# Constants built on chip, transfers shared out between two queues, and two sums and two copies moved between engines, in a kernel of linear attention and experts on eight cores

### Which function is being tuned?

```python
mod = (silu(c) @ wmod).reshape(B, 6, 1, -1);  sa, ca, ga, sb, cb, gb = ...
ga, gb = (2 * (g >= 0) - 1) * max(abs(g), 0.25)        # for g = ga, gb
h = layernorm(x) * (1 + ca) + sa
for i in range(12):                                    # 16 heads of 8 columns
    q, k, v = split(h @ Wqkv[i].T + bqkv[i])
    y = (q @ k.T) * 8 ** -0.5 @ v                      # per head, no softmax
    h = y @ Wproj[i].T + bproj[i] + h
x = x + ga * h
h = layernorm(x) * (1 + cb) + sb
scores = softmax(h @ Wg.T)                             # 8 experts, top 2 kept
comb = topk_2(scores) / (their sum + 1e-9)
for e in range(8):
    a, b = split(h @ W1[e].T + b1[e])                  # 256 columns each
    out += ((a * sigmoid(b)) @ Wo.T + bo) * comb[..., e]
x = x + gb * out
```

### What was edited?

The identity, the head mask and the centring matrix are built on chip (GpSimd fills and selects, ScalarE subtracts 1/128) and no longer loaded; `affine_select` keeps an element where an affine function of row and column passes a test and writes 0 elsewhere. Layer 0's weights come in one transfer, followed at once by layer 1's; the rows and columns of biases move to ScalarE's queue, and the ranks for the choice of experts to the end of SyncE's. GpSimd clears two tiles later, and several roundings and subtractions of the experts' weights stand one layer later. At the end VectorE copies the biases of units 12 and 15 earlier, and adds the products of experts 4 and 5, so GpSimd does 10 sums and not 12.

```diff
--- before.py
+++ after.py
...
@@ -53,9 +54,11 @@
     LAST = L - 1
+    SUMMED = tuple(e for e in range(1, E - 1) if e != PAIR - 1)
     WQ, WK, WV, WP = (slice(i * P, (i + 1) * P) for i in range(4))
     WKV, WP_ROWS = slice(P, 3 * P), slice(4 * P, 5 * P)
-    LOW_BY_DVE, LOW_BY_POOL = range(1, E, 2), range(0, E, 2)
+    LOW_BY_DVE, LOW_BY_POOL = (1, 3, 5, 7), (0, 2, 4, 6)
+    HEAD = P // N_HEAD
     BIAS_PARTS = (slice(ROWS_ON_PE, L // 2), slice(L // 2, L))
...
@@ -192,29 +195,23 @@
             sp.dma_start(x_sb[:], x.rearrange("(p t) c -> p t c", p=P)).then_inc(S["x_in"], 16)
-            sp.dma_start(w_sb[:, 0, 0:3 * P], w_layer[0][:, 0:3 * P]).then_inc(S["w_first_in"], 16)
-            sp.wait_ge(S["bias_rows_zeroed"], 1)
-            sp.dma_start(bias_rows[0:1, :], b_kv[0:ROWS_ON_PE].rearrange("(o l) c -> o (l c)", o=1)
-                         ).then_inc(S["bias_rows_in"], 16)
-            sp.dma_start(bcol_sb[:], b_cols).then_inc(S["bcol_in"], 16)
-            sp.dma_start(w_sb[:, 0, 3 * P:5 * P], w_layer[0][:, 3 * P:5 * P]).then_inc(w_in[0], 16)
+            load_layer(0)
             load_layer(1)
-            sp.dma_start(mask_sb[:], consts[:, 2 * P:3 * P + E]).then_inc(S["mask_in"], 16)
-            sp.dma_start(ident_sb[:], consts[:, 0:P]).then_inc(S["ident_in"], 16)
             load_layer(2)
             load_biases(0)
             for layer in range(3, L):
                 load_layer(layer)
                 if layer == 5:
                     sp.dma_start(b1_sel_sb[:], b1_sel).then_inc(S["b1_sel_in"], 16)
+                if layer >= 5:
+                    sp.dma_start(w1_sb[:, layer - 5, :], w1_t[:, layer - 5, :]).then_inc(w1_in[layer - 5], 16)
                 if layer == 6:
                     load_biases(1)
-                if layer >= 5:
-                    sp.dma_start(w1_sb[:, layer - 5, :], w1_t[:, layer - 5, :]).then_inc(w1_in[layer - 5], 16)
                 if layer == 8:
                     sp.dma_start(wmod_sb[:], wmod_rest).then_inc(S["wmod_in"], 16)
             sp.dma_start(w1_sb[:, E - 1, :], w1_t[:, E - 1, :]).then_inc(w1_in[E - 1], 16)
-            for dst, src in ((wg_sb[:], wg_t), (wo_sb[:], wo_t), (bo_sb[:], bo_row.partition_broadcast(P))):
+            for dst, src in ((wg_sb[:], wg_t), (wo_sb[:], wo_t), (bo_sb[:], bo_row.partition_broadcast(P)),
+                             (rank, consts[:, 3 * P:3 * P + E])):
                 sp.dma_start(dst, src).then_inc(S["small_in"], 16)
...
@@ -239,8 +236,18 @@
-            for tile in (f32(b1_parts[:]), f32(sel_r[:])):
-                nc.gpsimd.memset(tile, 0.0).then_inc(S["rows_zeroed"], 1)
+            nc.gpsimd.memset(ident, 1.0).then_inc(S["ones_built"], 1)
+            nc.gpsimd.memset(head_mask, HEAD ** -0.5).then_inc(S["ones_built"], 1)
+            pool.wait_ge(S["ones_built"], 1)
+            nc.gpsimd.affine_select(ident, ident, [[1, P]], ALU.is_equal, 0.0, base=0,
+                                    channel_multiplier=-1).then_inc(S["ident_built"], 1)
+            pool.wait_ge(S["ones_built"], 2)
+            heads = head_mask.rearrange("p (h d) -> p h d", d=HEAD)
+            nc.gpsimd.affine_select(heads, heads, [[-HEAD, N_HEAD], [0, HEAD]], ALU.is_ge, 0.0, base=0,
+                                    channel_multiplier=1).then_inc(S["head_built"], 1)
+            pool.wait_ge(S["head_built"], 1)
+            nc.gpsimd.affine_select(heads, heads, [[HEAD, N_HEAD], [0, HEAD]], ALU.is_ge, 0.0, base=HEAD - 1,
+                                    channel_multiplier=-1).then_inc(S["mask_built"], 1)
...
@@ -269,6 +276,12 @@
+            def low_weights(e):
+
+                pool.wait_ge(S["w1_rounded"], e + 1)
+                nc.gpsimd.tensor_tensor(w1_lo[:, e, :], w1_sb[:, e, :], f32(w1_hi[:, e, :]),
+                                        ALU.subtract).then_inc(S["low_by_pool"], 1)
+
             def bias_tiles(layer):
...
@@ -291,16 +304,17 @@
                 bias_tiles(layer)
-                if layer - 4 in LOW_BY_POOL:
-
-                    e = layer - 4
-                    pool.wait_ge(S["w1_rounded"], e + 1)
-                    nc.gpsimd.tensor_tensor(w1_lo[:, e, :], w1_sb[:, e, :], f32(w1_hi[:, e, :]),
-                                            ALU.subtract).then_inc(S["low_by_pool"], 1)
-            pool.wait_ge(S["b1_sel_in"], 16)
-            pool.wait_ge(S["rows_zeroed"], 2)
-            nc.gpsimd.tensor_copy(sel_r[0:2 * E], sel_raw.rearrange("k (e p) -> k e p", e=E)
-                                  ).then_inc(S["sel_ready"], 1)
+                if layer == 1:
+                    for tile in (f32(b1_parts[:]), f32(sel_r[:])):
+                        nc.gpsimd.memset(tile, 0.0).then_inc(S["rows_zeroed"], 1)
+                if layer == 8:
+                    pool.wait_ge(S["b1_sel_in"], 16)
+                    pool.wait_ge(S["rows_zeroed"], 2)
+                    nc.gpsimd.tensor_copy(sel_r[0:2 * E], sel_raw.rearrange("k (e p) -> k e p", e=E)
+                                          ).then_inc(S["sel_ready"], 1)
+                if layer - 5 in LOW_BY_POOL:
+
+                    low_weights(layer - 5)
             reciprocal_root(var_eps2[:], rstd2[:], "eps2_done", "rstd2_done")
...
@@ -312,18 +326,21 @@
             pool.wait_ge(S["gb_step"], 3)
-            pool.wait_ge(S["small_in"], 48)
+            pool.wait_ge(S["small_in"], 64)
             for j in range(NJ):
                 nc.gpsimd.tensor_tensor(wo_gain[:, j, :], wo_sb[:, j, :], gb_row, ALU.mult).then_inc(S["wo_gain_ready"], 1)
             nc.gpsimd.tensor_tensor(bo_gain[:], bo_sb[:], gb_row, ALU.mult).then_inc(S["wo_gain_ready"], 1)
-            for e in range(1, E - 1):
+            for step, e in enumerate(SUMMED):
                 for t in range(NT):
-                    pool.wait_ge(S["gm_ready"], e * NT + t + 1)
-                    if e > 1:
-                        pool.wait_ge(S["acc_step"], (e - 2) * NT + t + 1)
-                    before = gm[:, 0, t] if e == 1 else acc[:, t]
+                    if e == PAIR:
+                        pool.wait_ge(S["pair_ready"], t + 1)
+                    else:
+                        pool.wait_ge(S["gm_ready"], e * NT + t + 1)
+                    if step > 0:
+                        pool.wait_ge(S["acc_step"], (step - 1) * NT + t + 1)
+                    before = gm[:, 0, t] if step == 0 else acc[:, t]
                     nc.gpsimd.tensor_tensor(acc[:, t], before, gm[:, e, t], ALU.add).then_inc(S["acc_step"], 1)
...
@@ -403,10 +420,9 @@
                 if layer == 0:
-                    pe.wait_ge(S["ident_in"], 16)
+                    pe.wait_ge(S["ident_built"], 1)
                     for dst, part in ((t_bank, FIRST), (u_bank, SECOND)):
                         mm(dst[:, FIRST], ident, tu[:, part], stop=False).then_inc(S["seeded"], 1)
-                    pe.wait_ge(w_in[0], 16)
                     weights_ahead(1)
...
@@ -565,7 +581,10 @@
             act.dma_start(c_mod_sb[:], c_mod).then_inc(S["c_mod_in"], 16)
-            act.dma_start(center[:], consts[:, P:2 * P]).then_inc(S["center_in"], 16)
+            act.wait_ge(S["bias_rows_zeroed"], 1)
+            act.dma_start(bias_rows[0:1, :], b_kv[0:ROWS_ON_PE].rearrange("(o l) c -> o (l c)", o=1)
+                          ).then_inc(S["bias_rows_in"], 16)
+            act.dma_start(bcol_sb[:], b_cols).then_inc(S["bcol_in"], 16)
             act.wait_ge(S["consts_built"], 2)
...
@@ -578,6 +597,8 @@
+            act.wait_ge(S["ident_built"], 1)
+            nc.scalar.activation(center[:], ident, ACT.Copy, bias=-1.0 / P).then_inc(S["centre_built"], 1)
             act.wait_ge(S["mod1_mm"], 1)
...
@@ -585,7 +606,7 @@
                 nc.scalar.activation(zn[:, t, :], xc[:, t, :], ACT.Copy, scale=rstd[:, t:t + 1]).then_inc(S["zn_ready"], 1)
-            act.wait_ge(S["center_in"], 16)
+            act.wait_ge(S["centre_built"], 1)
             act.wait_ge(S["mod1_ready"], 2)
...
@@ -633,16 +654,19 @@
                     copy_lost(1)
-                if layer == 1:
+                if layer == 2:
                     act.wait_ge(S["b1_sel_in"], 16)
                     nc.scalar.activation(b1_hi[:], b1_raw, ACT.Copy).then_inc(S["b1_rounded"], 1)
-                if 2 <= layer < 2 + E:
-
-                    e = layer - 2
+                def round_weights(e):
                     act.wait_ge(w1_in[e], 16)
                     nc.scalar.activation(w1_hi[:, e, :], w1_sb[:, e, :], ACT.Copy).then_inc(S["w1_rounded"], 1)
+
+                if 3 <= layer < 3 + E - 1:
+                    round_weights(layer - 3)
                 if layer + 2 <= LAST:
                     copy_lost(layer + 2)
+                if layer == 3 + E - 2:
+                    round_weights(E - 1)
...
@@ -780,7 +804,7 @@
-            spare_work = {3: bias_parts, 5: lambda: low_weights(1), 7: lambda: low_weights(3),
+            spare_work = {4: bias_parts, 6: lambda: low_weights(1), 8: lambda: low_weights(3),
```

(40 more changed lines are left out.)

### What does the profiler show before the change?

One profiled execution on the slowest core, in us unless ns is written; L12 is line 12 of the kernel. 1 busy time (PEld: TensorE's weight loads), 2 busy tenths in 40 slices (PEclk: granted clock), 3 DMA queues, 4 the chain that ended last, 5 costly groups with the idle time before them and its releaser, 6 DMA issues.

```text
span 73.7 us, 1428 instructions; the slowest of 8 cores (70.2 to 73.7 us)
## 1 busy us (share of the span) xinstructions
PE 66.3 (90%) x439; PEld 58.3 (79%) x439; DVE 43.1 (58%) x160; ACT 36.1 (49%) x113; POOL 40.1 (54%) x75
## 2 busy tenths in 40 slices
PE   4999918999999999999999999979979999978870
PEld 4986707999999999999999999859848888655450
DVE  2062614045447674762965568891846997699960
ACT  1638400425936638475474835604050789974500
POOL 7333760024382993897499199200398049998300
PEclk9999996599999999999999999999999999999998
DMA  0858989999998999997875100000000000000002
GB/s 2 230 101 176 194 201 261 260 306 372 303 296 266 277 304 349 286 298 255 187 181 153 36 0 0 0 0 9 0 0 4 0 0 0 0 0 0 0 0 71
DMA packets 5737, 9.91 MB, mean 134 GB/s; under 512 B 849, under 2 KB 2257, under 8 KB 5730
## 3 DMA queue, kind: packets, MB, share of 16 engines
q1 hardware_dynamic: 5442, 9.63, 47.0%
q10 hardware_dynamic: 288, 0.20, 0.8%
HBM read 9.69 MB, written 0.13 MB: 133 GB/s over the span
## 4 chain that ended last, share of the span: by engine, by line
PE 64%; DMA 10%; DVE 8%; ACT 7%; SPq 4%; issue 3%; POOL 1%; DVEq 0%
PE bank L333 62%; DMA ident_sb<-consts 10%; ACT bank L672 3%; ACT sig L665 3%; DVE gm L882 2%; DVE bank L888 2%; DVE x_bo L947 1%; POOL rstd L240 1%; PE bank L516 1%; DVE x L845 1%; PE bank L553 1%; SPq L202 1%; SPq L188 1%; SPq L200 1%; SPq L195 1%
## 5 line engine op out<-in xcount | busy, mean ns | idle before, releaser
L727 DVE SCALAR_TENSOR_TENSOR k<-bkv_sb,bank 128x128 f32<-128x128 f32 x12 | 3.5, 289 | 12.9 <-PE bank L333 12.8
L284 POOL TENSOR_SCALAR gq_bias<-one_g,bq_left 128x128 f32<-128x128 f32 x9 | 5.4, 604 | 9.5 <-ACT bq_left_mean L611 9.5
L621 ACT ACTIVATE s<-bank 128x128 f32<-128x128 f32 x12 | 3.3, 278 | 12.4 <-PE bank L333 12.4
L333 PE MATMUL bank<-w_sb,tu 128*128 128x128 f32 x48 | 8.1, 285 | 0.1
L287 POOL TENSOR_SCALAR u_bias<-one_g,beta 128x128 f32<-128x128 f32 x10 | 8.0, 795 | 0.0
L882 DVE SCALAR_TENSOR_TENSOR gm<-bank,kept,sig 128x256 f32<-128x256 f32 x16 | 7.2, 478 | 1.3 <-ACT sig L665 1.1
L603 ACT ACTIVATE w_ahead<-bank 128x256 f32<-128x256 f32 x11 | 4.2, 384 | 6.9 <-PE bank L333 6.9
L333 PEld LDWEIGHTS bank<-w_sb,tu 128*128 128x128 f32 x48 | 7.0, 200 | 0.5 <-DVE tu L716 0.2
L665 ACT ACTIVATE sig<-bank 128x256 f32<-128x256 f32 x16 | 6.0, 382 | 2.7 <-PE bank L333 2.7
L333 PE MATMUL bank<-w_sb 128*128 128x256 f32 x22 | 7.3, 419 | 0.0
L333 PE MATMUL bank<-w_hi,h_hi 128*128 128x512 f32 x16 | 6.6, 414 | 0.8 <-DVE bank L888 0.7
(11 more groups left out here) (162 smaller groups left out, 172.9 us busy)
## 6 DMA issues: line engine op xcount, KB each, us to landing
w_sb<-w_layer SPq DMA_DIRECT2D x11, 320.0 KB, 12.0
w_sb<-w_t SPq DMA_DIRECT2D x8, 256.0 KB, 12.6
w_sb<-b_sel SPq DMA_DIRECT2D x1, 1280.0 KB, 13.2
bkv_sb<-b_kv SPq DMA_DIRECT2D x1, 768.0 KB, 13.0
bkv_sb<-b_kv SPq DMA_DIRECT2D x1, 512.0 KB, 10.2
wmod_sb<-wmod_rest SPq DMA_DIRECT2D x1, 256.0 KB, 13.3
w_sb<-w_layer SPq DMA_DIRECT2D x1, 192.0 KB, 3.9
c_mod_sb<-c_mod ACTq DMA_DIRECT2D x1, 128.5 KB, 3.3
```

The source lines that it names most:

```text
L284: nc.gpsimd.tensor_scalar(gq_bias[:, layer, :], one_g[:], bq_left[:, layer:layer + 1], None, ALU.mult).then_inc(S["gq_bias_ready"], 1)
L333: return nc.tensor.matmul(dst, lhs_t, rhs, start=start, stop=stop, skip_group_check=True)
L621: nc.scalar.activation(s[:], s_bank[:, FIRST], ACT.Copy).then_inc(S["s_ready"], 1)
L727: nc.vector.scalar_tensor_tensor(out=k[:], in0=bkv_sb[:, layer, FIRST], scalar=share, in1=k_bank[:, FIRST], op0=ALU.mult, op1=ALU.add).the ...
```

### What were the times without the change?

| | us |
|---|---|
| median of 3 runs | 75.22 |
| lowest and highest | 74.91, 75.86 |
| the profiled execution, its own time | 75.46 |
| its span on the slowest core (5) | 73.7 |
| spans of cores 0 to 7 | 72.3, 72.5, 72.4, 73.5, 72.4, 73.7, 70.2, 73.3 |
| mean granted clock of cores 0 to 7 | 0.994, 0.994, 0.996, 0.971, 1.000, 0.972, 1.000, 1.000 |
| busy on core 5: TensorE, VectorE, ScalarE, GpSimd | 66.3, 43.1, 36.1, 40.1 |

### What was expected?

The prediction took the start as the limit: TensorE idle until the identity lands at 11.36 us, then a layer at clock 0.61. With the end near zero, 75.2 - 2.2 = 73.0 us, range 71.5 to 74.7.

### Did it help?

The kernel now needs 2.0% more time.

The changed kernel takes 76.15 us (median of 18 runs) where the kernel before takes 75.33 beside it (18 runs); the ratio is 1.0197, 95% interval 1.0154 to 1.024. So it is slower by 2.0%, about 1.5 us; the interval leaves no doubt that it is slower, and lies on both sides of 2%. The medians are of all runs while the ratios leave disturbed ones out, which is why the two medians lie only 0.8 us apart, and as the profiled executions of the last two experiments count as disturbed, of their traces only what a disturbance does not touch is read.

What follows compares the result with a forecast made beforehand.

Steps and rivals of the forecast that it cites:

- the price of the end: Closing stretch: earlier bias copies fill VectorE's 0.7 us gap, two sums of some 0.4 us join it; net near zero.
- the gain at the start: Start of the kernel: shorter wait for identity and less low clock, counted as 2.2 us for the slowest core.
- Two sums of some 0.4 us join VectorE and use its gap of 0.7 us, so the end comes out near zero.: End, VectorE: copies fill the gap between 65.74 and 66.44 us, sums priced by a 0.42 us add; net near zero.
- GpSimd has two sums less, but its chain ended before VectorE's already.: End, GpSimd: two sums fewer, but its chain already ended before VectorE's; no size of its own given.
- VectorE's copies of the biases for units 12 and 15, moved up.: End: TensorE waits for these copies; moving them up fills VectorE's 0.7 us gap, within a net near zero.
- The clock.: Layer after the start's idle time, 4.40 us at clock 0.61; closing the gap should remove most, worth up to 1.2 us.
- 1.4 to 1.7 us off the wait for the identity, up to 1.2 us of clock, together 2.2 us for the slowest core.: Start, cores 3 and 5: shorter wait plus restored clock, counted as 2.2 us, not 3, because other cores keep waits.
- The small transfers on ScalarE's queue.: Start: small transfers moved to ScalarE's queue might land late, costing another 0.9 us in the strongest slower case.
- its worst case: Whole kernel: sums stretch VectorE's end by 0.8 us, layers wait for weights and biases, small transfers late 0.9 us; 76.9 us.
- The limit that the prediction named as next: Start, after the identity wait: layer 1's weights, issued ahead of the small transfers, expected near 9.7 to 10 us.

Runs made afterwards that it cites:

- the last two experiments: Changed kernel with old end and bias columns back on SyncE's queue: 74.12 us; changed kernel with only the unit 12 and 15 copies put back late: 76.75 us, ratio 1.0254.

### Why was the prediction wrong?

The prediction had 73.0 us (71.5 to 74.7), 2.2 us faster, all of it from the start, and put the end down as near zero. The kernel came out 2.0% slower. Two steps failed: the price of the end, which is what made it slower, and the gain at the start, which stayed out.

**The main cause is the end.** Two of the twelve sums of gated products moved from GpSimd to VectorE, in the middle of GpSimd's chain. GpSimd then stood idle for 2.10 and 0.36 us until they were done, ended its chain 0.8 us later than before (11.3 us after the choice of experts, not 10.5), and TensorE, which has to turn the sum, waited 1.62 us with nothing to do. Its granted clock then fell, to a mean of 0.65 in the 2 us after the wait. From the choice of experts to the last output the kernel took 15.35 us and not 13.44. With the end put back alone, that stretch took 13.35 us and the kernel ran at 1.0002 of the time before. With only the two sums given back to GpSimd it took 13.06 us and ran at 0.9917 (0.9865 to 0.9968). With the whole change, and matmuls to no purpose in TensorE's gap, the clock stayed at 1.00, the stretch took 14.17 us and the ratio was 1.0101. So of the end the low clock costs 1.2 us (0.5 to 1.4 us over the cores) and the sums on VectorE 1.1 us, or 1.3 us where VectorE's two copies stand late as before the change.

Step by step, as the prediction had them:

- *Two sums of some 0.4 us join VectorE and use its gap of 0.7 us, so the end comes out near zero.* This step failed. The gap was not idle: in it, from 65.65 to 66.31 us, VectorE computed `two`, a product of 128x2 elements. The first sum took 0.42 us, as priced, but the second took 0.71, the products with the output bias (x_bo) 1.23 us where they took 0.84, and the tiny product `share` 0.50 where it took 0.15. The last three read two operands from SBUF and ran beside a GpSimd sum, as the last section shows. VectorE's last product ended 0.5 us later after the choice of experts than before.
- *GpSimd has two sums less, but its chain ended before VectorE's already.* True of the kernel before, and the wrong question. What counted was when the new operand of the chain would be there. The chain of running sums takes its terms in order, and the sum of experts 4 and 5 can't be made before the product of unit 10 is, on an engine that also has a copy and another product to do ahead of it. Before, GpSimd was the one that was behind: its sums ran without a gap until the last, which waited 0.32 us. Now it met its term late twice.
- *VectorE's copies of the biases for units 12 and 15, moved up.* The prediction had them as filling VectorE's gap. They did what they were for: alone they save 0.3 us, and TensorE finishes the last unit 9.0 us after the choice of experts and not 10.3 us after it. But in the change that earlier finish only made TensorE's gap longer.
- *The clock.* The prediction priced a low clock at the start, where it saw one, and did not ask whether the change would open a gap elsewhere. In all 19 executions of the changed kernel whose clocks were kept, the slowest core has a mean clock of 0.977 or less, and it is that core which sets the time. No single core has it always: between one and eight of the eight do, most often two to four, and in each execution the slowest core is one of them. With TensorE kept busy no core of the four executions had it. The eight records of the output product took 1.88 us in the low stretch and 1.13 us with TensorE kept busy. The Trainium skill ("TensorE: Matmul & The Clock Gate", What's actually happening) has the clock at 1.2 or 2.4 GHz by recent activity, and this agrees: the stretch from 70.0 to 71.0 us on core 3 reads 0.50.
- *1.4 to 1.7 us off the wait for the identity, up to 1.2 us of clock, together 2.2 us for the slowest core.* Right in mechanism and size on the core it was read from: core 5 had the second layer's k 2.95 us earlier, and the clock of 0.61 there became 1.00. Wrong as a sum for the slowest core, though it had been cut for other cores' waits: with the start changed alone the median fell from 74.89 to 74.29, and the ratio was 1.0002 (0.996 to 1.0044). Two things were missed. One is that the low clock of the profile is not in every execution. Of the 25 of the kernel before that ran beside these, 14 had a slowest core at a mean clock of 0.977 or less, and took 74.78 to 76.93 us; ten of the other eleven took 74.02 to 74.28. Where it was absent the changed start won nothing: seven of its ten executions were without it and took 74.20 to 74.59 us. (Which stretch was slow is known for the profiled executions alone.) The other is a new limit. On some cores TensorE starts slowly (a 128x512 product at 2.05 us for its two records, where others take 1.10), before and after the change, and those cores reach the second layer's k at 14.0 to 14.9 us whatever has landed. Three of eight had it in the profile before. They stood just behind the cores that waited for the identity, and were the new limit. Their sign, the first write of the state U at 9.3 to 9.6 us on cores 0 to 2, where the others had it at 7.2 to 8.1, was in the trace before and was not looked for.
- *The small transfers on ScalarE's queue.* The prediction named them as late only in its worst case, by 0.9 us. They did come late: GpSimd first used the bias columns at 7.8 to 10.2 us and not at 5.7 to 7.0, which held VectorE's first copy of the state T on core 7 until 12.28 us, and TensorE behind it for 1.9 us. The limit that the prediction named as next, layer 1's weights near 9.7 to 10 us, held TensorE nowhere for more than 0.16 us. Core 7 wrote the second layer's k at 14.55 us, as late as the cores that start slowly. With the columns back on SyncE's queue, and the end as before, they were in use at 5.8 to 7.0 us again, but the median moved only from 74.29 to 74.12, since slow starts set the slowest core. The Trainium skill ("DMA: Bandwidth & Descriptors", Issuing engines are not separate DMA queues) has it that ScalarE's and SyncE's transfers share the same engines, and nothing in the trace speaks against it: with three whole layers issued by 2.6 us, ahead of the columns' landing, another queue brought them no earlier.

The slow starts are a low clock of TensorE until about 10 us, as the last section shows. What stays open is why the full clock comes that late on some cores, which was not tried. The fastest run (72.63 us, end as before, columns back on SyncE's queue) had all eight cores at 70.1 to 70.9 us, where the nine others had one to three at 72.0 to 72.8, so it was very likely one without a slow start.

### What carries over to other kernels?

Before you move an element of a running sum to another engine, ask when the new term will be ready in the order in which the chain takes it. An engine that is behind, and so never waits, loses its lead the moment that it is given less work and a later operand. Whatever frees TensorE earlier ahead of a wait should be priced with the clock that follows: here a gap of 1.6 us cost as much in clock (1.2 us) as the later sums cost by themselves (1.1 us), and the same gap filled with matmuls to no purpose left the clock at 1.00. And a gain at the start that is read from the slowest core ends at the next slowest: list the same milestone on all cores before you sum, and look in several executions whether what you want to win back is there in each.

### What did the runs show of the hardware?

**VectorE waits for GpSimd where both read SBUF.** `two` is a product of 128x2 elements with SBUF operands. Before the change GpSimd's sums ran without a gap beside it; after it GpSimd is idle at that point. First before, on core 5, then after, on core 3:

```profile
65.65 0.66 DVE L933 SCALAR_TENSOR_TENSOR two<-total,kept_sum 128x2 f32<-128x2 f32 x1
...
67.88 0.15 DVE L942 TENSOR_TENSOR share<-kept_sum,inv 128x2 f32<-128x2 f32 x1
```

```profile
64.49 0.15 DVE L968 SCALAR_TENSOR_TENSOR two<-total,kept_sum 128x2 f32<-128x2 f32 x1
...
66.39 0.50 DVE L977 TENSOR_TENSOR share<-kept_sum,inv 128x2 f32<-128x2 f32 x1
```

For `share` it is the other way round: 0.15 us when GpSimd is idle, 0.50 us when it began 0.24 us after a GpSimd sum of 0.71 us, and so it ended with that sum. The gated products, which read PSUM and SBUF, took 0.47 to 0.48 us in either case. The Trainium skill ("SBUF — State Buffer", SBUF: two separate sides) has a pair of SBUF ports that VectorE and GpSimd take in turn, for whole instructions, among others where VectorE has two SBUF inputs and GpSimd reads SBUF. The traces agree: the loser waits to the end of the other's instruction. The two moved sums fit too: where GpSimd stood idle they took 0.40 to 0.42 us each (both of them with the copies late), and the second one, which in the changed kernel began beside a GpSimd sum, took 0.71. So a sum moved from GpSimd to VectorE is not priced by its own 0.42 us as long as other sums stay on GpSimd.

**TensorE's clock fell after gaps of 1.6 and of 0.9 us.** In the profiled execution of the changed kernel it fell on all eight cores, 0.5 to 2.4 us after TensorE had begun to work again behind a gap of 1.6 us. In the other 18, of which only means were kept, one to four cores have a mean clock of 0.977 or less. Behind a gap of 0.92 us it fell on two cores of eight, and behind one of 0.50 us (the sums back on GpSimd) on none of the profiled execution.

**A slow start is the low clock, though the windows read 1.00.** The windows from 0 to 9 us give 1.00 on every core, but on some the same matmuls take 1.6 to 1.9 times as long until about 10 us (0.63 against 0.39 us, 2.05 against 1.10), and the time is lost: their first write of the state U comes 1.0 to 2.6 us later. The clock records in the traces tell why. They begin with the first stretch at full clock, and what lies ahead of them is counted as full. They begin at 9.5 to 10.6 us on the cores with a slow start, and at 4.0 to 6.1 us on the others (22 and 30 cores in the seven traces; four more have no record). A 128x128 product takes 0.42 us ahead of that point, on every core, and 0.28 us behind it. Two of them take 0.63 us on a core with a slow start, and as long in the stretch of core 5 before the change where a clock of 0.50 is on record:

```profile
12.00:14.00 2.00, 2.00 (x10) 1.82 (x9) 0.64 (x2) 0.38 (x1) 0.00 (x0) 0.50 0.99 252
```

```profile
13.51 0.64 PE L333 MATMUL bank<-q,m 128*128 128x128 f32 x2
```

So a core that starts slowly is found by the length of the same matmul on all cores, not by the windows' clock.
